# Heads of a two-layer encoder: queries and keys made as token rows and turned by transposing transfers

## The chip, the cores and the metric

The kernel runs on one core of a Trainium2 chip. The metric is the device time of one execution in microseconds, the median of the runs shown. Five engines work beside each other, each with its own queue of instructions: TensorE (PE) multiplies matrices and writes into PSUM (8 banks of 512 f32 columns), VectorE (DVE) and ScalarE (ACT) read PSUM, GpSimd (POOL) works on SBUF alone, SyncE (SP) issues transfers. They are ordered against each other by semaphores only.

## The reference

`x` is (8, 512, 128): 8 batches of 512 tokens. Four sublayers follow each other, each on normalised rows and each added to `x`:

```python
x = x + _L0_attn_ref(_layernorm(x), ...)     # one head, scores times a Gaussian mask
x = x + _L0_ffn_ref(_layernorm(x), ...)      # 16 experts, the best one of each token, with a capacity
x = x + _L1_attn_ref(_layernorm(x), W_qkv)   # one head
x = x + _L1_ffn_ref(_layernorm(x), ...)      # the part that the change touches
```

The last begins with an attention of 16 heads, 8 columns each, over the 512 tokens of a batch:

```python
q = (src @ Wq + bq).reshape(B, T, N_HEAD, HEAD_DIM)
k = (src @ Wk + bk).reshape(B, T, N_HEAD, HEAD_DIM)
v = (src @ Wv + bv).reshape(B, T, N_HEAD, HEAD_DIM)
scores = jnp.einsum('bqhd,bkhd->bhqk', q, k) * scale
probs = jax.nn.softmax(scores, axis=-1)
attn = jnp.einsum('bhqk,bkhd->bqhd', probs, v).reshape(B, T, D_MODEL)
attn = attn @ Wo + bo
x = _layer_norm(src + attn, ln1_g, ln1_b)
```

and goes on with 4 experts, one for each token.

## The kernel before

The stages run one after the other: one head with mask (`one_head_*`, names A), 16 experts (`first_*`), one head (`one_head_*`, names C1), the heads (`heads_*`, names M), the 4 experts (`second_*`). The change touches the heads and the end of C1, where the first batch's head queries and keys (`hq`, `hk`) are already made.

**The heads.** The 16 heads of a batch are worked in G = 4 groups of 4; a group is numbered n = 4 b + g, b from 0 to 7. Queries and keys are kept as sums of two f16 numbers (hi and lo). Head j of the group lies on rows 32 j to 32 j + 31: `qs1` holds (hi, hi, lo) of the 8 query columns in its rows 0 to 23, and row 24 for the maximum; `ks` holds (hi, lo, hi) and a one in row 24. A product over those 32 rows gives the scores of the head in nearly f32.

**Scores twice.** The unit S (n, p), p from 0 to 7, multiplies queries (128 tokens) with all 512 keys for two heads, into a pair of banks (`score`, L913); VectorE takes the maximum of each row, negated, into `mrow` (`row_max`, L1078). There are two such pairs of banks, so a score waits for the maximum two scores before it. The unit q2 (n) then turns the 4 x 128 maxima of the group by products with the unit matrix (L988) on top of a copy of `qs1` (L990); ScalarE copies the sum to `qs2` (L1046). So `qs2` has the negated maximum in row 24, and the unit T (n, k), k from 0 to 15, multiplies keys (128) with all 512 queries, already shifted, into one of three banks (`turned`, L924). ScalarE takes the exponential (L1029), and four such tiles go into the product with the values (`mix`, L938).

**The order** is written out by hand in `units(u)`: step u has the two T of its place, and the S that comes LEAD steps ahead. S (n, 7) stands at u = 8 n + 7 - LEAD, T (n, 0) at u = 8 n; q2 (n) stands at u = 8 n - 2. TensorE, ScalarE and VectorE all go through the same list, each doing its part. Beside them stand, once per batch: xT, Q, K, V (turned rows, queries, keys and values of the next batch, at steps 1, 3, 4 and 8 of a batch), BT, AT, WO (the outcome of the batch before) and, in batches 2, 4, 6 and 7, RK (the routing of the rows that are done, with VectorE's `choose` and `place`).

**The split and the spread.** Q and K come with channels on partitions. ScalarE adds the bias into `qT`, `kT` (L1035, L1039); GpSimd's `split` (L1240, L1242) makes hi and lo; SP's `spread_pieces` (L1301) moves them by 24 transfers of 32 KB a batch to their rows in `qs1` and `ks`, which were filled with zeros and ones at the start. `score` waits for all 24 of its batch. GpSimd goes on from `split` to `normalised` (rows of a later batch), `dispatch` (rows to the experts) and `norm1` (rows of the batch before).

Of the kernel before, what the change touches and what calls it, by code (L numbers as in the profile page):

```python
# [12 lines left out]
ALU = mybir.AluOpType  # L13
# [38 lines left out]
for name, width in (("q0", D), ("k0", D), ("v0", D), ("o0", D), ("g0", E0), ("q1", D), ("k1", D), ("v1", D),  # L52
                    ("qh", D), ("kh", D), ("vh", D), ("oh", D), ("ident", D), ("gauss", S), ("bq0", 1), ("bk0", 1),
                    ("bv0", 1),
                    ("bqh", 1), ("bkh", 1), ("bvh", 1), ("one24", 1)):
    WCOL[name] = (at, at + width)
    at += width
# [4 lines left out]
for name, width in (("bo0", D), ("bg0", T * E0), ("rev0", E0), ("boh", D), ("g1", D), ("b1", D),  # L62
                    ("g2", D), ("b2", D), ("rw", D), ("rb", 1), ("iota", P), ("iota256", U1), ("tile", NT), ("place", 1)):
# [10 lines left out]
def build(nc, x_in, w_in, r_in, c_in, pack0_in, pack1_in, out):  # L74
# [5 lines left out]
    with ctx:  # L80
# [109 lines left out]
        qhi = sb("qhi", [P, S], F16)  # L190
        qlo = sb("qlo", [P, S], F16)
        khi = sb("khi", [P, S], F16)
        klo = sb("klo", [P, S], F16)
        ks = sb("ks", [P, 2, G, S], F16)
        qs1 = sb("qs1", [P, 2, G, S], F16)
        qs2 = sb("qs2", [P, 2, S], F16)
        mrow = sb("mrow", [P, 2, T, P], F16)
# [3 lines left out]
        atT = sb("atT", [P, 2, PAIR])  # L201

# [9 lines left out]
        READY = 8  # L212
# [62 lines left out]
        def one_head_pe(pe, s, layer, out_product):  # L275
# [157 lines left out]
        def one_head_act(act, s, bq, bv):  # L433
# [23 lines left out]
            def head_copy(name):  # L457
# [3 lines left out]
                else:  # L461
                    nc.scalar.activation(hq if name == "q" else hk, bank[3][:, :], ACT.Identity, bias=W(f"b{name}h")
                                         ).then_inc(s["h" + name], 1)
# [358 lines left out]
        LEAD = 11  # L822
# [4 lines left out]
        TURNS = {"T", "xT", "Q", "K", "V", "q2", "AT"}  # L827
# [4 lines left out]
        def units(u):  # L832

            if u < 0:
# [3 lines left out]
                if u == -2:  # L838
                    at.append(("q2", 0, 0))
# [21 lines left out]
            if i == 6 and n + 1 < B * G:  # L861
                at.append(("q2", n + 1, 0))
# [26 lines left out]
        SPREAD = 24 * 16  # L889

        def heads_pe(pe):
# [12 lines left out]
            def score(unit):  # L904
                _, n, p = unit
                if p == 0 and n % G == 0:
                    pe.wait_ge(s["spread"], SPREAD * (n // G + 1))
                first = ring_s(unit)
                t, par, g = p // 2, n // G % 2, n % G
                for a in range(2):  # L910
                    j = 2 * (p % 2) + a
                    rows = slice(32 * j, 32 * j + 32)
                    ins = nc.tensor.matmul(bank[first + a], qs1[rows, par, g, t * P:(t + 1) * P], ks[rows, par, g, :],  # L913
# [3 lines left out]
            def turned(unit):  # L917
                _, n, k = unit
                if k == 0:
                    pe.wait_ge(s["t_free"], T_NO["q2", n, 0] + 1)  # L920
# [3 lines left out]
                nc.tensor.matmul(x, ks[rows, n // G % 2, n % G, c * P:(c + 1) * P], qs2[rows, n % 2, :],  # L924
# [19 lines left out]
            def do(unit):  # L944
# [71 lines left out]
        def heads_act(act):  # L1016
            s = M

            def do(unit):
# [12 lines left out]
                elif kind == "Q":  # L1032
                    if b > 1:
                        act.wait_ge(s["q_split"], b)
                    ins = nc.scalar.activation(qT[:, :], x, ACT.Identity, bias=W("bqh"))  # L1035
                elif kind == "K":
                    if b > 1:
                        act.wait_ge(s["k_split"], b)
                    ins = nc.scalar.activation(kT[:, :], x, ACT.Identity, bias=W("bkh"))  # L1039
# [5 lines left out]
                elif kind == "q2":  # L1045
                    ins = nc.scalar.copy(qs2[:, b % 2, :], x)  # L1046
# [180 lines left out]
        def heads_pool(p):  # L1227
# [3 lines left out]
            def split(b):  # L1231

                if b > 0:
                    p.wait_ge(s["spread"], SPREAD * b)
# [445 lines left out]
```

## Time and profile before

| | us |
|---|---|
| median of 3 runs (849.27 to 851.43) | 849.79 |
| the profiled execution, its own time | 852.22 |
| its span in the profile | 850.4 |
| a batch of the heads | 44.6 |

The profile is one execution. Busy times of an engine are sums over instructions; the chain of waits follows the last instruction back to what released it, and so shows which work ended last at each place.

### The profile page before, as it was taken

The numbers are of one execution on the slowest core, as the hardware profiler recorded it, in microseconds if no ns is written. First come the engines' busy times: TensorE is split into PE (matmuls) and PEld (weight loads), VectorE is DVE, ScalarE is ACT, GpSimd is POOL, SyncE is SP. The second block draws the span as 40 slices with busy tenths as digits, with TensorE's granted clock in tenths as the row PEclk, the third lists the DMA queues.
The fourth block names the chain that finished last, engine by engine and source line by source line (L and its number), as shares of the span: only waits on it lengthen the run. The fifth ranks groups of instructions, "written<-read, shape, count | busy, mean of one in ns | idle before, by whom it ended". The sixth has DMA issues, their size and how long they took to land.

```text
span 850.4 us, 16033 instructions
## 1 busy us (share of the span) xinstructions
PE 709.1 (83%) x5752; PEld 416.1 (49%) x5752; DVE 582.5 (68%) x1331; ACT 505.6 (59%) x1102; POOL 366.0 (43%) x398
## 2 busy tenths in 40 slices
PE   2999887399839999699999999999999999179990
PEld 1566665289717777333333333333333333068880
DVE  2467777233226764879898989898998993527772
ACT  0454453033206565279898988988898988046660
POOL 5165676800087754230333336231712243217774
PEclk9999999599959999779999999999999999689995
DMA  4998000157410000000000002000201010258750
GB/s 156 345 421 361 13 13 25 46 151 223 136 37 25 16 6 31 8 24 15 27 14 21 19 14 76 8 32 1 89 1 39 2 52 13 94 163 233 236 160 24
DMA packets 39006, 71.70 MB, mean 84 GB/s; under 512 B 5637, under 2 KB 29182, under 8 KB 36368
## 3 DMA queue, kind: packets, MB, share of 16 engines
q1 hardware_dynamic: 33984, 59.80, 21.1%
q0 software_dynamic: 4800, 9.82, 3.5%
q8 instruction: 46, 0.75, 0.4%
q10 hardware_dynamic: 144, 1.06, 0.4%
q14 instruction: 32, 0.26, 0.1%
HBM read 33.82 MB, written 31.68 MB: 77 GB/s over the span
## 4 chain that ended last, share of the span: by engine, by line
PE 49%; DVE 22%; issue 11%; ACT 8%; POOL 5%; DMA 3%; SPq 0%; POOLq 0%; ACTq 0%; DVEq 0%
DVE mrow L1078 13%; PE psum L938 8%; PE psum L361 6%; PE psum L384 6%; ACT shared L1029 6%; PE psum L924 4%; PE psum L753 4%; PE psum L765 3%; PE psum L371 3%; POOL out L1480 2%; PE psum L319 2%; PE psum L348 1%; PE psum L913 1%; PE psum L960 1%; PE psum L964 1%
## 5 line engine op out<-in xcount | busy, mean ns | idle before, releaser
L1078 DVE TENSOR_REDUCE mrow<-psum 128x2 f16<-128x1024 f32 x256 | 298.9, 1222 | 29.4 <-PE psum L913 26.5
L1029 ACT ACTIVATE shared<-psum 128x512 f32<-128x512 f32 x512 | 267.0, 604 | 33.3 <-PE psum L924 28.3
L938 PE MATMUL psum<-shared,vh 128*32 128x256 f32 x2048 | 161.9, 395 | 0.0
L924 PE MATMUL psum<-qs,ks 32*128 32x512 f16 x512 | 135.0, 389 | 4.0 <-ACT shared L1029 3.6
L913 PE MATMUL psum<-ks,qs 32*128 32x512 f16 x512 | 101.0, 395 | 10.3 <-DVE mrow L1078 9.7
L924 PEld LDWEIGHTS psum<-qs,ks 32*128 32x128 f16 x512 | 39.8, 91 | 122.2 <-ACT shared L1029 82.7
L469 ACT ACTIVATE pr<-psum,nmax 128x512 f32<-128x512 f32 x64 | 44.0, 687 | 78.3 <-DVE nmax L568 77.1
L384 PEld LDWEIGHTS psum<-vv,pr 128*128 128x128 f32 x512 | 64.3, 191 | 16.4 <-issue 14.6
L938 PEld LDWEIGHTS psum<-shared,vh 128*32 128x32 f32 x2048 | 42.9, 109 | 59.5 <-issue 42.5
L384 PE MATMUL psum<-vv,pr 128*128 128x128 f32 x512 | 68.8, 278 | 0.0
L568 DVE TENSOR_REDUCE nmax<-psum 128x1 f32<-128x512 f32 x64 | 43.8, 684 | 32.8 <-PE psum L361 32.7
L1240 POOL CAST qhi<-qT 128x512 f16<-128x512 f32 x7 | 4.3, 609 | 143.1 <-ACT qT L1035 143.1
L681 POOL DMA_INDIRECT x_rows<-expert_rows,slot_all x32 | 32.6, 1019 | 71.3 <-DMA expert_rows<-yo 62.8
L1273 POOL DMA_INDIRECT slots<-x_rows,slot_all x32 | 31.7, 989 | 41.8 <-DVE slot_all L1138 33.2
L476 ACT COPY pr<-psum 128x512 f32<-128x512 f32 x64 | 36.5, 588 | 16.9 <-PE psum L371 16.9
L1480 POOL DMA_INDIRECT out<-yo,ids x38 | 41.8, 1099 | 9.8 <-issue 9.5
L1388 ACT ACTIVATE pr<-psum,shared 128x256 f32<-128x256 f32 x76 | 30.9, 470 | 21.8 <-PE psum L1349 21.8
L1349 PE MATMUL psum<-exT,shared 128*128 128x256 f32 x152 | 38.1, 395 | 5.4 <-DMA shared<-experts 3.9
L580 DVE SCALAR_TENSOR_TENSOR x_rows<-psum,rinv,x_rows 128x128 f32<-128x128 f32 x64 | 22.3, 349 | 26.8 <-PE psum L384 24.1
L371 PE MATMUL psum<-w_all,pr 128*128 128x128 f32 x256 | 39.6, 278 | 0.9 <-ACT pr L469 0.9
L804 DVE TENSOR_SCALAR pr<-psum,shared 128x256 f32<-128x256 f32 x32 | 14.0, 479 | 34.3 <-PE psum L753 34.3
L1362 PE MATMUL psum<-shared,pr 128*128 128x128 f32 x304 | 36.9, 275 | 0.0
(224 smaller groups left out, 1267.2 us busy)
## 6 DMA issues: line engine op xcount, KB each, us to landing
shared<-experts SPq DMA_DIRECT2D x35, 578.0 KB, 4.8
slots<-rg SPq DMA_DIRECT2D x17, 1040.0 KB, 27.1
rg<-slots SPq DMA_DIRECT2D x19, 260.0 KB, 3.0
x_rows<-x SPq DMA_DIRECT2D x8, 256.0 KB, 2.8
slots<-rg SPq DMA_DIRECT2D x2, 1024.0 KB, 6.1
rg<-slots SPq DMA_DIRECT2D x16, 128.0 KB, 2.3
expert_rows<-yo SPq DMA_DIRECT2D x16, 128.0 KB, 4.1
qs<-qhi SPq DMA_DIRECT2D x64, 32.0 KB
```

The source lines that it names most:

```text
L361: nc.tensor.matmul(bank[4 + t % 2][:, :], qT[:, t * P:(t + 1) * P], kT[:, :] if gated else xnT[:, :], start=True, stop=True).then_inc(s["s ...
L371: ins = nc.tensor.transpose(bank[6 + t % 2][:, c * P:(c + 1) * P], pr[:, t % 2, c * P:(c + 1) * P], W("ident"))
L384: ins = nc.tensor.matmul(bank[Z_BANK[t]][:, 0:D], prT[:, t % 2, c * P:(c + 1) * P], vv[:, c, :], start=(c == 0), stop=(c == T - 1))
L469: nc.scalar.activation(pr[:, t % 2, :], bank[4 + t % 2][:, :], ACT.Exp, bias=nmax[:, t:t + 1], accum_out=rsum[:, t:t + 1]).then_inc(s["p"], 1)
L568: nc.vector.tensor_reduce(nmax[:, t:t + 1], bank[4 + t % 2][:, :], AX, ALU.max, negate=True).then_inc(s["nmax"], 1)
L913: ins = nc.tensor.matmul(bank[first + a], qs1[rows, par, g, t * P:(t + 1) * P], ks[rows, par, g, :], start=True, stop=True)
L924: nc.tensor.matmul(x, ks[rows, n // G % 2, n % G, c * P:(c + 1) * P], qs2[rows, n % 2, :], start=True, stop=True).then_inc(s["t_full"], 1)
L938: ins = nc.tensor.matmul(MIX[32 * j:32 * j + 32, part], vh[:, n // G % 2, at:at + 32], ptm[:, m % 4, j, part], start=(n % 2 == 0 and c == ...
L1029: ins = nc.scalar.activation(ptm[:, m % 4, k % 4, :], x, ACT.Exp, scale=SCALE_H)
L1078: return nc.vector.tensor_reduce(mrow[:, n % 2, t, 32 * j + 24:32 * j + 57:32], pair, AX, ALU.max, negate=True)
L1349: ins = nc.tensor.matmul(bank[4 * (u % 2) + 1 + c // 2][:, (c % 2) * PAIR:(c % 2 + 1) * PAIR], w, exT[:, u % 2, :], start=True, stop=True)
L1480: nc.gpsimd.indirect_dma_start(out=out, out_offset=bass.IndirectOffsetOnAxis(ap=ids[:, u % NI, t:t + 1], axis=0), in_=yo[:, u % NX, t, :], ...
```

## The change

Queries and keys are made as token rows (tokens on partitions) in place of channels: `head_product` and the units Q and K multiply the turned rows, 128 tokens at a time, with the weights, and put the columns in the order group, token tile, channel (`by_group`). ScalarE only copies; GpSimd's `split` adds the bias, copies hi twice and writes lo, into rows `qrows` and `krows` in which each head has 32 columns (hi, hi, lo, 0 and hi, lo, hi, 1). A transposing transfer on SP's queue turns a whole batch of them (512 KB) into `qs1` and one into `ks`. `row_max` writes the negated maximum into column 24 of the head in `qrows`, and a transposing transfer (128 KB) turns the rows of the group, maxima and all, into `qs2`. The unit q2 is gone from TensorE and ScalarE; LEAD is 13 in place of 11.

```diff
+        qrows = sb("qrows", [P, 2, G, T, D], F16)
+        krows = sb("krows", [P, G, T, D], F16)
+        ks = sb("ks", [P, 2, G, T, P], F16)
+        qs1 = sb("qs1", [P, 2, G, T, P], F16)
         qs2 = sb("qs2", [P, 2, S], F16)
-        mrow = sb("mrow", [P, 2, T, P], F16)
...
+        def by_group(ap, t):
+
+            return ap.rearrange("p (g t c) -> p g t c", g=G, t=T)[:, :, t, :]
...
             def head_product(name):
                 pe.wait_ge(s["hx"], 1)
-                nc.tensor.matmul(bank[3][:, :], W(name + "h"), hx, start=True, stop=True).then_inc(s["h" + name + "_ps"], 1)
+                for t in range(T):
+                    ins = nc.tensor.matmul(by_group(bank[3], t), hx[:, t * P:(t + 1) * P], W(name + "h"),
+                                           start=True, stop=True)
+                ins.then_inc(s["h" + name + "_ps"], 1)
...
-        LEAD = 11
+        LEAD = 13
...
-                if u == -2:
-                    at.append(("q2", 0, 0))
...
-            if i == 6 and n + 1 < B * G:
-                at.append(("q2", n + 1, 0))
...
                 if p == 0 and n % G == 0:
-                    pe.wait_ge(s["spread"], SPREAD * (n // G + 1))
+                    pe.wait_ge(s["q_in"], 16 * (n // G + 1))
+                    pe.wait_ge(s["k_in"], 16 * (n // G + 1))
...
                 if k == 0:
-                    pe.wait_ge(s["t_free"], T_NO["q2", n, 0] + 1)
+                    pe.wait_ge(s["q2_in"], 16 * (n + 1))
...
                 elif kind in ("Q", "K"):
                     pe.wait_ge(s["t_free"], T_NO["xT", b, 0] + 1)
-                    ins = nc.tensor.matmul(x, W("qh" if kind == "Q" else "kh"), xnT[:, :], start=True, stop=True)
+                    for t in range(T):
+                        ins = nc.tensor.matmul(by_group(x, t), xnT[:, t * P:(t + 1) * P],
+                                               W("qh" if kind == "Q" else "kh"), start=True, stop=True)
...
-                elif kind == "q2":
-                    pe.wait_ge(s["s_free"], S_NO["S", b, 7] + 1)
-                    for t in range(T):
-                        nc.tensor.matmul(x[:, t * P:(t + 1) * P], mrow[:, b % 2, t, :], C("ident"),
-                                         start=(t == 0), stop=False)
-                    ins = nc.tensor.matmul(x, C("ident"), qs1[:, b // G % 2, b % G, :], start=False, stop=True)
...
                     if b > 1:
                         act.wait_ge(s["q_split"], b)
-                    ins = nc.scalar.activation(qT[:, :], x, ACT.Identity, bias=W("bqh"))
+                    ins = nc.scalar.copy(qT[:, :], x)
...
-                elif kind == "q2":
-                    ins = nc.scalar.copy(qs2[:, b % 2, :], x)
...
-                return nc.vector.tensor_reduce(mrow[:, n % 2, t, 32 * j + 24:32 * j + 57:32], pair, AX, ALU.max, negate=True)
+                return nc.vector.tensor_reduce(qrows[:, n // G % 2, n % G, t, 32 * j + 24:32 * j + 57:32], pair, AX, ALU.max,
+                                               negate=True)
...
             def split(b):
 
-                if b > 0:
-                    p.wait_ge(s["spread"], SPREAD * b)
-                for name, src, hi, lo in (("q", qT[:, :] if b else hq, qhi, qlo), ("k", kT[:, :] if b else hk, khi, klo)):
+                for name, src in (("q", qT[:, :] if b else hq), ("k", kT[:, :] if b else hk)):
...
-                    nc.gpsimd.tensor_copy(hi[:, :], src).then_inc(s[name + "_hi"], 1)
-                    p.wait_ge(s[name + "_hi"], b + 1)
-                    nc.gpsimd.tensor_tensor(lo[:, :], src, hi[:, :], ALU.subtract).then_inc(s[name + "_split"], 1)
+                    if name == "q" and b >= 2:
+                        p.wait_ge(s["q2_in"], 16 * G * (b - 1))
+                    if name == "k" and b >= 1:
+                        p.wait_ge(s["k_in"], 16 * b)
+                    rows = (qrows[:, b % 2, :, :, :] if name == "q" else krows[:, :, :, :]).rearrange(
+                        "p g t (j c) -> p (g t j) c", c=32)
+                    step = DH if name == "q" else 2 * DH
+                    at = 2 * DH if name == "q" else DH
+                    src4 = src.rearrange("p (g t c) -> p g t c", g=G, t=T)
+                    bias = R(f"b{name}h").rearrange("p (g c) -> p g c", g=G).unsqueeze(2).broadcast_to([P, G, T, D // G])
+                    lines["gpsimd"](nc.gpsimd.tensor_tensor(src4, src4, bias, ALU.add))
+                    src8 = src.rearrange("p (a d) -> p a d", d=DH)
+                    if name == "q":
+                        nc.gpsimd.memset(rows[:, :, 3 * DH:3 * DH + 1], 0.0)
+                    both = rows[:, :, 0:2 * step].rearrange("p a (h d) -> p a h d", h=2)[:, :, :, 0:DH]
+                    lines["gpsimd"](nc.gpsimd.tensor_copy(both, src8.unsqueeze(2).broadcast_to([P, T * NH, 2, DH])))
+                    nc.gpsimd.tensor_tensor(rows[:, :, at:at + DH], src8, rows[:, :, 0:DH], ALU.subtract
+                                            ).then_inc(s[name + "_split"], 1)
...
         def heads_sp(sp):
-            for b in range(B):
-                spread_pieces(sp, b, "q", qs1, (qhi, qhi, qlo))
-                spread_pieces(sp, b, "k", ks, (khi, klo, khi))
+            s = M
+
+            def turn_pieces(b):
+                sp.wait_ge(s["q_split"], b + 1)
+                sp.dma_start_transpose(qs1[:, b % 2, :, :, :].rearrange("p g t n -> p (g t) n"),
+                                       qrows[:, b % 2, :, :, :].rearrange("p g t c -> p (g t c)")).then_inc(s["q_in"], 16)
+                sp.wait_ge(s["k_split"], b + 1)
+                sp.dma_start_transpose(ks[:, b % 2, :, :, :].rearrange("p g t n -> p (g t) n"),
+                                       krows[:, :, :, :].rearrange("p g t c -> p (g t c)")).then_inc(s["k_in"], 16)
+
+            def turn_maxima(n):
+                sp.wait_ge(s["s_free"], S_NO["S", n, 7] + 1)
+                sp.dma_start_transpose(qs2[:, n % 2, :].rearrange("p (t n) -> p t n", t=T),
+                                       qrows[:, n // G % 2, n % G, :, :].rearrange("p t c -> p (t c)")).then_inc(s["q2_in"], 16)
+
+            sp.wait_ge(s["ones"], 1)
+            turn_pieces(0)
+            for n in range(B * G):
+                turn_maxima(n)
+                if n % G == 1 and n // G + 1 < B:
+                    turn_pieces(n // G + 1)
```

Beside this, VectorE's fill of `mrow` at the start is gone (READY 7 for 8), GpSimd fills `qrows` with zeros and `krows` with zeros and ones where it filled `qs1` and `ks`, and the weights of queries and keys keep their columns in order.

## Rows read from the trace of the kernel before

**Rows 1.** The page: busy time, share of the span and instructions of each engine.
```profile
PE 709.1 (83%) x5752; PEld 416.1 (49%) x5752; DVE 582.5 (68%) x1331; ACT 505.6 (59%) x1102; POOL 366.0 (43%) x398
```
**Rows 2.** Windows, one batch: length, busy time (instructions) of each engine, clock, DMA.
```profile
core 0: us, PE busy (x) PEld busy (x) DVE busy (x) ACT busy (x) POOL busy (x), PEclk, DMA share, GB/s
410.00:454.60 44.60, 42.65 (x443) 15.90 (x443) 40.59 (x47) 39.71 (x85) 13.94 (x14) 1.00 0.06 19
```
**Rows 3.** The chain of waits, batches 1 to 7 of the heads, by line.
```profile
by line: DVE mrow L1078 29.7%; PE psum L938 16.9%; ACT shared L1029 12.5%; PE psum L924 9.6%; issue 5.8%; PE psum L996 3.0%; PE psum L913 2.6%; PE psum L960 2.3%; PE psum L964 2.3%; PE psum L988 2.0%; DVE stats L1102 2.0%; PE psum L1001 1.9
```
**Rows 4.** Timeline of VectorE: start, length, instructions; idle before. Last row batch 2.
```profile
413.44 1.23 DVE L1078 TENSOR_REDUCE mrow<-psum 128x2 f16<-128x1024 f32 x1 [1.81 <-PE psum L913]
...
420.37 5.00 DVE L1078 TENSOR_REDUCE mrow<-psum 128x2 f16<-128x1024 f32 x4 [0.65 <-PE psum L913]
...
438.98 9.24 DVE L1078 TENSOR_REDUCE mrow<-psum 128x2 f16<-128x1024 f32 x8 [0.23 <-PE psum L913]
448.68 3.49 DVE L1078 TENSOR_REDUCE mrow<-psum 128x2 f16<-128x1024 f32 x3 [0.46 <-PE psum L913]
...
483.59 8.02 DVE L1078 TENSOR_REDUCE mrow<-psum 128x2 f16<-128x1024 f32 x7 [0.23 <-PE psum L913]
```
**Rows 5.** The chain of waits in order of time, batch 1: start, length.
```profile
410.91 1.13 PE psum L960 x2
...
415.12 0.33 PE psum L988 x4
415.45 0.22 PE psum L990
...
418.31 1.09 PE psum L964 x8
...
429.73 4.52 DVE mrow L1078 x4
...
437.40 0.40 PE psum L988 x4
```
**Rows 6.** Timeline, the lead, batch 0 and the last steps: VectorE and ScalarE.
```profile
355.70 9.19 DVE L1078 TENSOR_REDUCE mrow<-psum 128x2 f16<-128x1024 f32 x8 [0.99 <-PE psum L913]
...
379.16 30.98 DVE L1078 TENSOR_REDUCE mrow<-psum 128x2 f16<-128x1024 f32 x27 [0.86 <-PE psum L913]
...
708.45 5.01 ACT L1029 ACTIVATE shared<-psum 128x512 f32<-128x512 f32 x10
```
**Rows 7.** Timeline of SP's issues of the spreading transfers, batch 1.
```profile
419.22 1.37 SPq L1301 DMA_DIRECT2D qs<-qhi  x2
```
**Rows 8.** Timeline of ScalarE, batch 1 and the start of batch 2.
```profile
408.70 0.59 ACT L1055 COPY otm<-psum 128x512 f32<-128x512 f32 x1
...
410.13 0.73 ACT L1035 ACTIVATE qT<-psum,w_all 128x512 f32<-128x512 f32 x1
...
433.37 0.60 ACT L1055 COPY otm<-psum 128x512 f32<-128x512 f32 x1
...
453.31 0.59 ACT L1055 COPY otm<-psum 128x512 f32<-128x512 f32 x1
```
**Rows 9.** Timeline of GpSimd: a fill at the start, then batches 1 and 2.
```profile
3.38 0.33 POOL L1550 MEMSET vh<- 128x128 f32 x1
...
434.72 1.28 POOL L1259 TENSOR_TENSOR x_rows<-x_rows,r_all 128x512 f32<-128x512 f32 x1
...
457.43 0.61 POOL L1240 CAST khi<-kT 128x512 f16<-128x512 f32 x1
458.12 1.16 POOL L1242 TENSOR_TENSOR klo<-kT,khi 128x512 f16<-128x512 f32 x1
```
**Rows 10.** The page: transfers by issue, KB each, median us from issue to landing.
```profile
shared<-experts SPq DMA_DIRECT2D x35, 578.0 KB, 4.8
...
rg<-slots SPq DMA_DIRECT2D x16, 128.0 KB, 2.3
```
**Rows 11.** Timeline, end of the layer before: GpSimd's key cast, the first scores.
```profile
331.60 0.61 POOL L1240 CAST khi<-otm 128x512 f16<-128x512 f32 x1 [6.34 <-ACT otm L462]
...
347.57 0.40 PE L913 MATMUL psum<-ks,qs 32*128 32x512 f16 x4 [0.45 <-DVE x_rows L580]
```

More of the change, by code:

```diff
@@ L54 @@
                     ("bv0", 1),
-                    ("bqh", 1), ("bkh", 1), ("bvh", 1), ("one24", 1)):
+                    ("bvh", 1)):
     WCOL[name] = (at, at + width)
@@ L62 @@
 for name, width in (("bo0", D), ("bg0", T * E0), ("rev0", E0), ("boh", D), ("g1", D), ("b1", D),
-                    ("g2", D), ("b2", D), ("rw", D), ("rb", 1), ("iota", P), ("iota256", U1), ("tile", NT), ("place", 1)):
+                    ("g2", D), ("b2", D), ("rw", D), ("bqh", D), ("bkh", D), ("rb", 1), ("iota", P), ("iota256", U1), ("tile", NT), ("place", 1)):
     RCOL[name] = (at, at + width)
@@ L210, in __missing__ @@
                 return self[name]
-        READY = 8
+        READY = 7
         consts = sem("consts_loaded")
@@ L461, in head_copy @@
                 else:
-                    nc.scalar.activation(hq if name == "q" else hk, bank[3][:, :], ACT.Identity, bias=W(f"b{name}h")
-                                         ).then_inc(s["h" + name], 1)
+                    nc.scalar.copy(hq if name == "q" else hk, bank[3][:, :]).then_inc(s["h" + name], 1)
             def exp(it, t, first):
@@ L912, in score @@
                     rows = slice(32 * j, 32 * j + 32)
-                    ins = nc.tensor.matmul(bank[first + a], qs1[rows, par, g, t * P:(t + 1) * P], ks[rows, par, g, :],
+                    ins = nc.tensor.matmul(bank[first + a], qs1[rows, par, g, t, :], ks[rows, par, g, :, :],
                                            start=True, stop=True)
@@ L923, in turned @@
                 rows = slice(32 * j, 32 * j + 32)
-                nc.tensor.matmul(x, ks[rows, n // G % 2, n % G, c * P:(c + 1) * P], qs2[rows, n % 2, :],
+                nc.tensor.matmul(x, ks[rows, n // G % 2, n % G, c, :], qs2[rows, n % 2, :],
                                  start=True, stop=True).then_inc(s["t_full"], 1)
@@ L1038, in do @@
                         act.wait_ge(s["k_split"], b)
-                    ins = nc.scalar.activation(kT[:, :], x, ACT.Identity, bias=W("bkh"))
+                    ins = nc.scalar.copy(kT[:, :], x)
                 elif kind == "V":
@@ L1293, in heads_pool @@
             dispatch(len(ROUNDS) - 1)
-        def spread_pieces(queue, b, name, dst, pieces):
-            queue.wait_ge(M[name + "_split"], b + 1)
-            for j in range(4):
-                for piece, src in enumerate(pieces):
-                    at = 32 * j + DH * piece
-                    queue.dma_start(dst[at:at + DH, b % 2, :, :], src[32 * j:32 * j + 32, :]).then_inc(M["spread"], 16)
-        def heads_sp(sp):
-            for b in range(B):
-                spread_pieces(sp, b, "q", qs1, (qhi, qhi, qlo))
-                spread_pieces(sp, b, "k", ks, (khi, klo, khi))
+        def heads_sp(sp):
+            s = M
[16 more added lines that the diff above has]
+                    turn_pieces(n // G + 1)
         def second_sp(sp, s):
@@ L1524, in _ @@
             nc.vector.memset(rg[:, :, :, 2 * D:], float(PAD)).then_inc(ready, 1)
-            nc.vector.memset(mrow[:, :, :, :], 0.0).then_inc(ready, 1)
             v.wait_ge(consts, 48)
@@ L1553, in _ @@
             one_head_pool(p, A, R("bo0"))
[L1555 to L1557 removed]
+            nc.gpsimd.memset(qrows[:, :, :, :, :], 0.0)
+            lines["gpsimd"](nc.gpsimd.memset(krows[:, :, :, :], 0.0))
+            nc.gpsimd.memset(krows[:, :, :, 3 * DH::32], 1.0).then_inc(M["ones"], 1)
             deviations, normalised = heads_norm_pool(p)
@@ L1589, in lay_out @@
     w = np.zeros((P, WTOT), f)
-    spread = [(4 * g + j) * DH + d for j in range(4) for d in range(DH) for g in range(G)]
     mixed = [(4 * (2 * u + s) + j) * DH + e for u in range(2) for j in range(4) for s in range(2) for e in range(DH)]
@@ L1603, in lay_out @@
     put("v1", x["L1_attn_W_qkv"][2 * D:3 * D, :].T)
-    put("qh", x["L1_ffn_Wq"][:, spread])
-    put("kh", x["L1_ffn_Wk"][:, spread])
+    put("qh", x["L1_ffn_Wq"])
+    put("kh", x["L1_ffn_Wk"])
     put("vh", x["L1_ffn_Wv"])
@@ L1634, in lay_out @@
     row("rw", x["L1_ffn_router_w"][:, 0])
+    row("bqh", x["L1_ffn_bq"])
+    row("bkh", x["L1_ffn_bk"])
     row("rb", x["L1_ffn_router_b"])
```

17 lines of the change are left out of this document (1 added, 16 removed).

## The prediction

> **What bounds the kernel now.** I read the page first, then the windows, the chain and the timelines of the heads, the only part that the change touches. The page says that VectorE is busy 582.5 us of 850.4 [rows 1]; that is an average over stages, so it decides nothing. One batch of the heads takes 44.6 us, and in it VectorE is busy 40.59, ScalarE 39.71 and TensorE 42.65 [rows 2]: three engines near their limit, passing work in a ring. The chain of waits over the heads says the same: VectorE's maxima (L1078) have 29.7%, the mixing products (L938) 16.9%, ScalarE's exponentials (L1029) 12.5%; of the work that goes, L988 has 2.0% [rows 3]. So taking out work pays only where VectorE isn't the last to finish, and never more than VectorE's idle time, 44.6 - 40.59 = 4.0 us a batch. VectorE's timeline shows where it idles: 1.81 us behind the K product, 0.65 behind V, 0.23 and 0.46 behind the two later q2 products of the batch [rows 4]. In a batch with a routing block (2, 4, 6 and 7 by the order in `units`) VectorE has more to do, and in its later half only the 0.23 is left [rows 4].
>
> **What goes: the turned-maximum product (q2), 32 times.** It is four 128-column products (L988), a 512-column product (L990) and a ScalarE copy (L1046). In the chain of batch 1 its products stand for 0.33 + 0.22 = 0.55 us in the batch's first group and, with 0.40 for the four, for 0.40 + 0.22 = 0.62 in the third and, alike, the fourth; ScalarE's copy lies beside TensorE's next mixing product. In the second group VectorE's 4.52 us of maxima end later, so q2 is worth nothing there [rows 5]. A batch without a routing block (1, 3, 5) gains 0.55 + 0.62 + 0.62 = 1.79 us. One with it gains 0.55 + 0.23 = 0.78, since no more idle is left. Batch 0 I count at nothing: its maxima run mostly without a gap, as in the lead [rows 6]. Sum: 3 x 1.79 + 4 x 0.78 = 8.5 us.
>
> **What goes: the 24 spreading transfers of a batch.** Two of them take SP 1.37 us [rows 7], 0.70 each with the gap, so some 17 us a batch, hidden behind the batch before. Worth nothing.
>
> **What changes on TensorE and ScalarE.** Q and K become four products of 128 columns in place of one of 512. V has that form today: 1.09 us in the chain, against 1.13 for K [rows 5]. Nothing. The bias leaves ScalarE: the activation into qT takes 0.73 us, a plain copy of that shape 0.59 [rows 8], and the former is on the way to K: 7 x 0.14 = 1.0 us gained.
>
> **What comes: LEAD 13 for 11.** Two more scores run ahead of the first turned product. VectorE takes 9.19 / 8 = 1.15 us for each, and nothing else works then [rows 6]: +2.3. In return two more of the last steps are without maxima, where ten exponentials take 5.01, a step 1.00, in place of 1.15 [rows 6]: -0.3. Cost 2.0 us.
>
> **What comes: GpSimd's longer split.** For each of q and k: a bias add against a broadcast row (1.28 us, as L1259), a copy of 1024 elements (twice the cast's 0.61 = 1.22) and a subtraction (1.16) [rows 9]; with a small fill and the gaps 4.0 for q and 3.75 for k, against 1.8 each. The copies have runs of 8 elements, which no row shows; 128 single elements take 0.33 [rows 9], so 128 runs hardly add more than that. Q's activation ends at 410.9 [rows 8], so in the times of batch 1 the splits end near 414.8 and 418.5. Behind them on GpSimd wait the normalising of the next batch and the residual norm, needed a batch or tens of us later. Nothing.
>
> **What comes: the turning transfers, two of 512 KB a batch and 32 of 128 KB.** No row shows a transposing transfer; this is the unknown on which the case turns. Below: a plain transfer of 128 KB lands in 2.3 us and one of 578 KB in 4.8 [rows 10]; with 0.70 of issue that is 3.0 and 5.5. Above: if turning goes by pieces at the pace of today's spreads (32 KB each 0.70 us), 4 x 0.70 + 2.3 = 5.1 us for a group's maxima and 16 x 0.70 + 2.3 = 13.5 for a batch's queries. I take 3.0 and 5.5, since the row nearest in size and in being one instruction is the plain one.
>
> Cover for a group's maxima: the last score of group n stands six steps ahead of its first turned product. A score waits for the maximum two scores before it (the ring has two pairs), so the maximum is done two steps later and four steps are left. The copies of the mixed pairs stand 16 steps apart: 408.70, 433.37 and 453.31 [rows 8], so a step is 24.67 / 16 = 1.54 us in the first half of a batch and 19.94 / 16 = 1.25 in the second, and the cover is 6.2 and 5.0 us. 3.0 fits, with 2 us over; 5.1 is just the edge. If the cover goes, TensorE stands at the first turned product, in order, and behind it the next scores and mixes, so ScalarE and after one held pair VectorE too: what is late is then paid 31 times.
>
> The two pages of the Trainium skill that bear on this pull apart, and nothing above hangs on them. "VectorE: DVE Perf Modes", section The three transpose paths, gives 1309 ns for a 128x128 two-byte transpose by DMA; if that scaled with blocks, a group's maxima would take 5.2 us and a batch's queries 20.9, both estimates from that page. "Advanced Engine Details and Errata", section X-Bar Transpose, expects transposes nearly as fast as plain copies, which would leave the sum as it is.
>
> SP's order is the second place. It issues group 4b+1's maxima, then waits for q's and k's split, and the maxima of 4b+2 stand behind both. Those maxima are ready at u = 32b+12, about 424.1, and needed at 32b+16, about 430.3 (steps of 1.54 from 408.70, which is u = 32b+2). With 5.5 us the k piece lands at 418.5 + 5.5 = 424.0 and the maxima at 427.1: nothing is late. At the start the first score leaves at 347.57, released by VectorE's last row of the layer before, and hk is cast at 331.60 [rows 11], so k lands at 331.6 + 3.75 + 5.5 = 340.9: covered, and at 13.5 late by 1.3, once.
>
> **Sum.** -8.5 - 1.0 + 2.0 = -7.5 us. The profiled execution took 852.22 us (span 850.4), so 844.7 in its own terms; it lies 2.4 above the median of the runs, 849.79, and the forecast is 849.8 - 7.5 = 842.3. Own range: if q2's time comes back only as VectorE's two gaps, 3 x 0.69 + 4 x 0.23 = 3.0 less 2.0 gives 848.8; if every batch but the first gains 1.79, 12.5 + 1.0 - 2.0 gives 838.3.
>
> **Rivals.** *No difference: q2 was hidden.* VectorE still has its 40.6 us a batch, and the 1.81 behind K stays; only its two gaps return, and LEAD takes them: 848.8. For it: VectorE leads the chain. Against it: in the chain q2 stands with full 0.55 to 0.62 between two TensorE pieces.
>
> *Slower: the batch's pieces hold up the queue.* Turning at the spreads' pace, SP issues q at 414.8 to 426.0 and k to 437.2, and the maxima of 4b+2 land at 437.2 + 5.1 = 442.3 where 430.3 wants them: 12 us late, seven times, +84, so 926. It decides from the point where both pieces together hold the queue past 430.3 - 3.0, 12.5 us after 414.8. For it: the present transfers do go at that pace, and two-byte elements are turned. Against it: one instruction replaces 12 issues.
>
> *Slower still: the transfers become the bound.* A batch turns 2 x 512 + 4 x 128 KB = 1.5 MB; below 1.5 MB in 44.6 us (34 GB/s) nothing can hide it. From rows, the slowest transfer is the spreading, 32 KB in 0.70 us, 46 GB/s [rows 7], so such a pace must be under all that this trace shows; at half of it, 23 GB/s, a batch takes 67 us, 8 x 22 = 176 more, and 1020. By the Trainium skill, "VectorE: DVE Perf Modes", section The three transpose paths, it would be 48 x 1.309 = 63 us a batch, an estimate, and 8 x 18 = 147 more.
>
> **Chances.** Forecast 0.58; no difference 0.13; pieces in the way, or maxima somewhat late each group (0.5 us beyond the cover is 31 x 0.5 = 15) 0.17; the transfers as the bound 0.12. A measurement of this kernel can tell 0.3% from no change, 2.5 us (its runs span 849.27 to 851.43). Faster by more than that 0.58, within it 0.13, slower 0.29. The range goes from 837 to 920: it leaves out the bound case, part of the other slow one and little below.
>
> **What would show it.** Right: L988, L990 and L1046 are gone; VectorE's gaps behind the third and fourth group's q2 are gone and that behind K is still there; turned products wait for ScalarE, never for a transfer; 128 KB turned lands in 3 to 4 us; the first turned product comes 2 us later. Wrong: TensorE idle ahead of the first turned product of each group with a transfer as releaser, or only at group 4b+2. Then the size of the transfer's price is what failed; if batches 1, 3 and 5 don't shrink by 1.8 us though nothing waits, it is the reading of the chain.

## The result and the profile after

The changed kernel takes 847.68 us, the median of 17 executions (845.39 to 849.93), beside 850.54 for the kernel before on the same chip (17 executions, 848.88 to 853.69): a ratio of 0.9968, 95% interval 0.9958 to 0.9978. That is 2.9 us less, where 7.5 were forecast. The profiled execution took 848.89 us, with a span of 847.1 in place of 850.4.

**What came as forecast.** The page's busy times, answering [rows 1], and a window of one batch, answering [rows 2] (same columns):

```profile
PE 700.4 (83%) x5688; PEld 421.2 (50%) x5688; DVE 580.6 (69%) x1330; ACT 490.2 (58%) x1070; POOL 393.9 (47%) x423
```
```profile
410.26:453.45 43.19, 41.07 (x436) 16.20 (x435) 40.37 (x47) 37.74 (x81) 17.52 (x17) 1.00 0.24 38
```

TensorE lost 9 us of work and ScalarE 15; the batch shrank by 1.4 us and VectorE is now busy 40.37 of its 43.19. The chain of waits over the same stretch says so too, against [rows 3]: VectorE's maxima went from 29.7% to 39.1%, and no line of q2 is left.

```profile
by line: DVE qrows L1070 39.1%; PE psum L936 16.1%; ACT shared L1023 9.9%; PE psum L922 9.2%; issue 4.3%; PE psum L959 2.4%; PE psum L964 2.3%; PE psum L995 1.9%; DVE stats L1095 1.9%; PE psum L911 1.8%; PE psum L990 1.6%; DVE x_rows L1091 
```

VectorE's timeline of batch 1, answering [rows 4] (start, length, line and operation, idle before and its releaser): the gap behind K is still there (1.72 for 1.81), the one behind V too; behind the third and fourth group's q2 there was 0.23 and 0.46, and now 21 maxima run without a gap.

```profile
413.62 1.23 DVE L1070 TENSOR_REDUCE qrows<-psum 128x2 f16<-128x1024 f32 x1 [1.72 <-PE psum L911]
...
420.36 5.00 DVE L1070 TENSOR_REDUCE qrows<-psum 128x2 f16<-128x1024 f32 x4 [0.68 <-PE psum L911]
...
429.64 23.93 DVE L1070 TENSOR_REDUCE qrows<-psum 128x2 f16<-128x1024 f32 x21
453.85 1.23 DVE L1070 TENSOR_REDUCE qrows<-psum 128x2 f16<-128x1024 f32 x1 [0.29 <-PE psum L911]
```

The transposing transfers, on which the case seemed to turn, from the list of transfers by issue (count, median us from issue to landing), SP's timeline, and what TensorE's turned products (L922) waited for (us, times):

```profile
qs<-qrows SPq DMA_TRANSPOSE x40, 2.3
ks<-krows SPq DMA_TRANSPOSE x8, 3.7
```
```profile
414.92 1.62 SPq L1306 DMA_TRANSPOSE qs<-qrows  x1
418.49 1.71 SPq L1309 DMA_TRANSPOSE ks<-krows  x1
422.89 1.19 SPq L1314 DMA_TRANSPOSE qs<-qrows  x1
```
```profile
  ACT shared L1023: 78.8, 190
...
  DMA qs<-qrows: 0.8, 2
```

A group's maxima (128 KB) land 2.3 us after the issue begins, a batch's keys (512 KB) after 3.7, where 3.0 and 5.5 were taken. (The 2.3 and 4.8 of [rows 10] run from the start of the issue too, so the forecast added 0.70 of issue once too often.) TensorE waited for them 0.8 us in the whole run. The split on GpSimd ended at 414.9 and 418.5, to a tenth as forecast:

```profile
413.73 1.16 POOL L1247 TENSOR_TENSOR qrows<-qT,qrows 128x512 f16<-128x512 f32 x1
...
417.30 1.16 POOL L1247 TENSOR_TENSOR krows<-kT,krows 128x512 f16<-128x512 f32 x1
```

**Where the time went.** ScalarE's copies of the mixed pairs are the milestones again, as in [rows 8]; batch 1 runs from the first to the last of these, 43.19 us for 44.61:

```profile
408.94 0.59 ACT L1047 COPY otm<-psum 128x512 f32<-128x512 f32 x1
...
410.38 0.63 ACT L1029 COPY qT<-psum 128x512 f32<-128x512 f32 x1
...
452.13 0.59 ACT L1047 COPY otm<-psum 128x512 f32<-128x512 f32 x1
```

| stretch | before | after | measured | forecast |
|---|---|---|---|---|
| start to the first maximum | 348.96 | 349.45 | +0.5 | 0 |
| first maximum to the second copy (lead, batch 0) | 59.74 | 59.49 | -0.25 | +2.3 |
| batches 1, 3, 5 | 44.61, 45.18, 45.07 | 43.19, 43.17, 43.18 | -5.3 | -5.8 |
| batches 2, 4, 6 (routing) | 45.94, 45.93, 45.30 | 46.31, 45.37, 44.72 | -0.8 | -2.8 |
| batch 7 to the last copy | 40.45 | 39.60 | -0.85 | -1.2 |
| **heads** | **372.22** | **365.03** | **-7.2** | **-7.5** |
| last copy to the end | 129.22 | 132.62 | **+3.4** | 0 |

The first maximum comes at 346.7 to 350.0 us in the 14 profiles of this document, so +0.5 lies within that scatter. The heads gave what was forecast, with errors in the terms that nearly cancel, and 3.4 us were lost behind them, where the change edits nothing. Of these, 1.1 lie between the last copy and the last stage's turned rows (27.61 us for 26.53): in the chain the last products of the heads (L995, L999 after) take 0.61 and 0.87 us for 0.41 and 0.53, at the lower clock, and the routed rows' transfer 5.53 for 5.18. The other 2.3 are lost behind the turned rows. The last stage works in 19 units of 256 rows; for each, TensorE turns the rows and then makes eight products of 256 columns (L1349, L1365). TensorE's timeline at its start, before and after (turned rows, then the first two units' products; times as in the traces):

```profile
747.71 0.69 PE L1341 MATMUL psum<-w_all,rg 128*128 128x128 f32 x2 [14.14 <-DMA rg<-slots]
748.86 3.28 PE L1349 MATMUL psum<-exT,shared 128*128 128x256 f32 x8 [0.46 <-ACT exT L1379]
...
753.32 1.99 PE L1349 MATMUL psum<-exT,shared 128*128 128x256 f32 x8 [0.97 <-ACT exT L1379]
```
```profile
742.09 0.69 PE L1357 MATMUL psum<-w_all,rg 128*128 128x128 f32 x2 [14.47 <-DMA rg<-slots]
743.24 3.78 PE L1365 MATMUL psum<-exT,shared 128*128 128x256 f32 x8 [0.46 <-ACT exT L1395]
...
748.21 3.73 PE L1365 MATMUL psum<-exT,shared 128*128 128x256 f32 x8 [0.76 <-ACT exT L1395]
```

The second unit's eight products take 1.99 us at a granted clock of 1.00 (2.4 GHz) and 3.73 at 0.50 (1.2 GHz). In both kernels TensorE comes out of 14 us of idleness; before, the clock rises within the first unit's work, after, only behind the second's. So the third unit starts 11.7 us behind the turned rows in place of 9.4, GpSimd's first write of finished rows to the output (767.98 before, 764.61 after) 22.5 in place of 20.3, and from that write to the end both kernels take 82.5 us.

A smaller loss of the same kind lies in batch 2, whose routing block makes VectorE late. TensorE, with less to do, waits 1.79 us ahead of the routing product (1.02 before), its clock falls, and the mixing products behind it take 1.08 us for eight in place of 0.64. Batches 4 and 6 have the same wait, and there the clock stays at 1.00, so the wait alone doesn't decide it. Batch 2, then batch 4:

```profile
492.50 0.21 PE L972 MATMUL psum<-oh,c_all 128*128 128x32 f16 x1 [1.79 <-DVE qrows L1070]
...
492.84 1.08 PE L936 MATMUL psum<-shared,vh 128*32 128x256 f32 x8
```
```profile
581.97 0.19 PE L972 MATMUL psum<-oh,c_all 128*128 128x32 f16 x1 [1.79 <-DVE qrows L1070]
...
582.29 0.64 PE L936 MATMUL psum<-shared,vh 128*32 128x256 f32 x8
```

### The profile page after: what moved, and what is told of

Same layout as the page of the kernel before. It is cut to its first block, busy times and chain, and to the rows that moved or that the text cites. A ratio compares the mean times of both kernels' runs of the same rounds, so it can differ in the third digit from the quotient of the medians.

```text
span 847.1 us, 15729 instructions
## 1 busy us (share of the span) xinstructions
PE 700.4 (83%) x5688; PEld 421.2 (50%) x5688; DVE 580.6 (69%) x1330; ACT 490.2 (58%) x1070; POOL 393.9 (47%) x423
## 4 chain that ended last, share of the span: by engine, by line
PE 46%; DVE 25%; issue 11%; ACT 7%; POOL 6%; DMA 3%; POOLq 0%; SPq 0%; ACTq 0%; DVEq 0%
DVE qrows L1070 16%; PE psum L936 7%; PE psum L365 6%; PE psum L388 6%; ACT shared L1023 5%; PE psum L922 4%; PE psum L756 3%; PE psum L768 3%; POOL out L1496 3%; PE psum L375 3%; PE psum L320 2%; PE psum L352 1%; PE psum L959 1%; PE psum L911 1%; PE psum L964 1%
## 5 line engine op out<-in xcount | busy, mean ns | idle before, releaser
L1070 DVE TENSOR_REDUCE qrows<-psum 128x2 f16<-128x1024 f32 x256 | 297.0, 1221 | 22.6 <-PE psum L911 21.3
L922 PE MATMUL psum<-qs,ks 32*128 32x512 f16 x512 | 141.9, 390 | 3.5 <-ACT shared L1023 3.4
L922 PEld LDWEIGHTS psum<-qs,ks 32*128 32x128 f16 x512 | 40.7, 91 | 113.0 <-ACT shared L1023 75.4
L1241 POOL TENSOR_TENSOR qT<-qT,r_all 128x512 f32<-128x512 f32 x7 | 8.9, 1274 | 131.0 <-ACT qT L1029 131.0
L1365 PE MATMUL psum<-exT,shared 128*128 128x256 f32 x152 | 40.4, 412 | 4.1 <-DMA shared<-experts 2.9
L911 PEld LDWEIGHTS psum<-ks,qs 32*128 32x128 f16 x512 | 24.2, 91 | 34.5 <-DVE qrows L1070 23.5
```

The lines of the kernel that those rows point to most:

```text
L911: ins = nc.tensor.matmul(bank[first + a], qs1[rows, par, g, t, :], ks[rows, par, g, :, :], start=True, stop=True)
L922: nc.tensor.matmul(x, ks[rows, n // G % 2, n % G, c, :], qs2[rows, n % 2, :], start=True, stop=True).then_inc(s["t_full"], 1)
L1070: return nc.vector.tensor_reduce(qrows[:, n // G % 2, n % G, t, 32 * j + 24:32 * j + 57:32], pair, AX, ALU.max, negate=True)
L1365: ins = nc.tensor.matmul(bank[4 * (u % 2) + 1 + c // 2][:, (c % 2) * PAIR:(c % 2 + 1) * PAIR], w, exT[:, u % 2, :], start=True, stop=True)
```

## The experiments

Theory: the heads gave 6 to 7 us, and the start of the last stage gave back 2 to 3.5 through TensorE's clock. Rival: the profile was an accident, and the heads gave only what the median shows. Each run's median, then its profile, in us:

| kernel | median; ratio to before, interval | heads | last copy to turned rows | turned rows to end | first two units' products |
|---|---|---|---|---|---|
| before | 850.54 | 372.22 | 26.53 | 102.69 | 3.28, 1.99 |
| after | 847.68; 0.9968 (0.9958 to 0.9978) | 365.03 | 27.61 | 105.01 | 3.78, 3.73 |
| e1, after again | 847.28; 0.9958 (0.9944 to 0.9972) | 365.24 | 27.48 | 105.75 | 3.78, 3.78 |
| e2, after, 17 products | 844.80; 0.9925 (0.9901 to 0.9950) | 365.22 | 27.63 | 105.02 | 3.78, 3.73 |
| e3, before, 17 products | 848.35; 0.9971 (0.9954 to 0.9987) | 372.08 | 27.27 | 101.92 | 1.99, 1.99 |
| e4, after, LEAD 12 | 862.28; 1.0131 (1.0106 to 1.0155) | 381.28 | 26.93 | 105.31 | 3.68, 1.99 |
| e5, after, 19 products | 844.21; 0.9931 (0.9914 to 0.9947) | 365.14 | 27.28 | 101.87 | 1.99, 1.99 |
| e6, before, 18 products | 848.60; 0.9979 (0.9967 to 0.9991) | 371.08 | 26.60 | 102.48 | 3.38, 1.99 |
| e7, after, LEAD 11 | 851.77; 1.0017 (0.9996 to 1.0038) | 368.66 | 26.68 | 102.82 | 3.19, 1.99 |
| e8, before, LEAD 13 | 852.73; 1.0034 (1.0011 to 1.0058) | 372.00 | 27.25 | 105.23 | 3.78, 3.78 |
| e9, before, no q2 | 846.91; 0.9945 (0.9922 to 0.9967) | 366.71 | 27.16 | 103.22 | 3.78, 1.99 |
| e10, e5 and one product in batch 2 | 845.54; 0.9938 (0.9919 to 0.9957) | 365.23 | 27.32 | 101.60 | 2.00, 1.99 |
| e11, after, LEAD 12, pairs swapped | 846.56; 0.9964 (0.9951 to 0.9977) | 366.93 | 26.57 | 103.22 | 3.78, 2.00 |
| e12, e11 and 19 products | 844.89; 0.9939 (0.9918 to 0.9960) | 366.58 | 26.83 | 101.82 | 1.99, 1.99 |

**e1, unchanged.** 

> The changed kernel once more, unchanged. Theory: the heads gave 6.5 us, but about 2.2 us are lost again at the start of the last stage, where TensorE comes out of an idle stretch and its first two groups of products took 3.8 and 3.7 us in the profile of after against 3.3 and 2.0 in that of before. Then this profile shows it again: both groups at 3.5 us or more, the last copy of mixed pairs at 714 to 715, about 847.7 us and a ratio near 0.997. Rival: that profile was one accident; then the second group takes 2.0 us here, the last copy of mixed pairs lies near 718, and the time is the same 847.7 because the heads gave only 3 us.

The profile repeats: heads 365.24, the last copy at 714.77, both units slow. The accident is out.

**e2 and e3, no idle TensorE ahead of the last stage.**

```diff
             heads_pe(pe)
+            for _ in range(12):
+                nc.tensor.matmul(MIX, W("ident"), W("gauss"), start=True, stop=True)
             second_pe(pe, X1)
```

and five of the same ahead of the last RK's waits. 

> The changed kernel with 17 products more on TensorE that nobody reads (5 ahead of the last routing product, 12 behind it, 512 columns each, about 1.13 us at 2.4 GHz), so that TensorE isn't idle ahead of the last stage. Theory: the stage's first groups of products take about 2.0 us each, some 3.5 us come back, about 844 us, ratio near 0.993. Rival (the start of the last stage is not what costs): within 1 us of the unchanged after, 847 to 848.5.

> The kernel before with the same 17 products. Theory: of its first two groups (3.3 and 2.0 us) only the first gets shorter, about 1.3 us back, 849.2 us; the distance between this and the changed kernel with the same 17 products is then the gain of the heads, 5 to 6.5 us. Rival: the distance stays at 3 us, and the heads gave no more than that.

TensorE's first turned rows and products, in e2 and in e3:

```profile
740.78 0.69 PE L1360 MATMUL psum<-w_all,rg 128*128 128x128 f32 x2 [2.61 <-DMA rg<-slots]
741.93 3.78 PE L1368 MATMUL psum<-exT,shared 128*128 128x256 f32 x8 [0.46 <-ACT exT L1398]
```
```profile
748.88 0.44 PE L1344 MATMUL psum<-w_all,rg 128*128 128x128 f32 x2 [2.09 <-DMA rg<-slots]
749.78 1.99 PE L1352 MATMUL psum<-exT,shared 128*128 128x256 f32 x8 [0.46 <-ACT exT L1382]
```

In e3 the clock stayed up, in e2 it fell in the 2.61 us that the filling left, and the stage took 105 us as ever. So e2's profile doesn't show the clock held. It is the slowest of its six executions, and the granted clock averaged over the whole execution was 0.934 in it and 0.936 to 0.940 in the other five, close to e5's below (0.937 to 0.940): those probably kept the clock up, which would fit a median 2.5 us under e1's (intervals that overlap), but no trace of them shows it. So the distance of 3.6 us between e2 and e3 isn't shown to be one of two kernels with the clock held.

**e5 and e6, filled further.** 14 products behind the heads in place of 12, and 13 in the kernel before. 

> The changed kernel with 19 products that nobody reads (5 ahead of the last routing product, 14 behind it). With 12 behind it 2.6 us of TensorE stood idle ahead of the last stage, and its first two groups of products still took 3.8 and 3.7 us there (granted clock 0.50); two more fill 2.0 of these 2.6. Theory: the clock now stays at its upper level, both groups take about 2.0 us, the stage from its first turned rows to the end takes about 102 us in place of 105 to 105.8, and the time is 2.5 to 3.5 us under that of the changed kernel, 844 or less, ratio near 0.992. Rival: the groups' products get shorter, but GpSimd's chain to the end doesn't, and the stage still takes 105 us.

> The kernel before with 18 products that nobody reads (5 and 13), both groups at 2.0 us as with 17. Theory: with the clock held up in both kernels, the distance of the changed one is what the heads gave, 6 to 7 us (first maximum to last copy of mixed pairs: 372.1 and 365.2 us in the profiles). Rival: 3 to 4 us, as between the kernels as they are.

TensorE in e5:

```profile
741.13 0.44 PE L1360 MATMUL psum<-w_all,rg 128*128 128x128 f32 x2 [0.52 <-DMA rg<-slots]
742.03 1.99 PE L1368 MATMUL psum<-exT,shared 128*128 128x256 f32 x8 [0.46 <-ACT exT L1398]
...
745.21 1.99 PE L1368 MATMUL psum<-exT,shared 128*128 128x256 f32 x8 [0.97 <-ACT exT L1398]
```

Both units at 1.99, the stage 101.87 in place of 105 to 105.8, and the whole kernel under e1 by 3.1 us in the medians, 2.3 by the ratios (3.1 by the ratio of the first measurement of after, 0.9968, whose interval lies wholly above e5's): the theory. In e6 the first unit was slow (3.38), against the expectation, yet the stretch behind the last copy took 129.1, as in e5 (129.15). The profiles of e5 and e6 lie 843.0 - 848.8 = -5.8 apart, all of it heads (-5.9); the medians -4.4, and with their intervals -2 to -6. That bears out the heads' gain. The heads of before took 372.1 to 372.2 us in two profiles and 371.1 in e6, and the traces say where most of that came from: the last 32 mixing products of batch 7 ran at the lower clock before (also after and in e1, e2, e3, e5, e7, e10: 3.4 to 3.6 us) and at the upper one in e6 (also in e4, e8, e9, e11, e12):

```profile
717.67 3.44 PE L938 MATMUL psum<-shared,vh 128*32 128x256 f32 x32
```
```profile
717.65 2.00 PE L938 MATMUL psum<-shared,vh 128*32 128x256 f32 x32
```

So 1.4 us of the heads are the clock's in either kernel, and heads are compared fairly only where these products agree, as in before and after.

**e8, the lead alone.** `LEAD = 13` in the kernel before. 

> The kernel before with LEAD 13 alone, all else as it was. By the prediction's term 2.0 us longer, 852.6, the first maximum to the last copy of mixed pairs 374.1 us in place of 372.1. Rival: the longer lead is made up for by the end of the first batch, and the time doesn't change (first copy of mixed pairs 40.7 us after the first maximum, as in both kernels).

First maximum to second copy: 61.40 for 59.74, so +1.66. The heads as a whole took 372.00, as without it, but 1.4 of what came back is the clock at the last 32 mixing products (2.00), so the lead cost about 1.2. And in this profile the kernel before has both units slow:

```profile
747.12 3.78 PE L1349 MATMUL psum<-exT,shared 128*128 128x256 f32 x8 [0.46 <-ACT exT L1379]
...
752.09 3.78 PE L1349 MATMUL psum<-exT,shared 128*128 128x256 f32 x8 [0.76 <-ACT exT L1379]
```

So the late clock doesn't need the changed code: this one has none of the new transfers, only its heads at another time. Over all 14 profiles the stretch from the turned rows to the end is 101.6 to 101.9 with no unit slow (4), 102.5 to 103.2 with the first slow (5), 105.0 to 105.8 with both (4). The one exception is e4, 105.3 with only the first slow: there TensorE stood 2.08 us for an expert's weights at 788.38, and the clock fell a second time (0.57 from 789 to 793).

**e9, q2 alone taken out.** In the kernel before the unit q2 is dropped from the order and `qs2` is filled once with zeros. 

> The kernel before without the turned-maximum products: the unit q2 and its copy are left out and qs2 stays at zero, so the shift by the maximum isn't applied and the turned products give zeros; everything else, the maxima and the spreads too, is done as before, with LEAD 11. The prediction's term: 8.5 us less over the heads (363.6 in place of 372.1 from the first maximum to the last copy of mixed pairs), the first batch as before, 1.8 in batches 1, 3 and 5, 0.8 in the others. Rival, read from the changed kernel (heads 7.0 less, LEAD 13 alone 1.7 more at the start): the first batch gains about 1.9 too, the batches with a routing block less than 0.8, 364 to 365 in all. In time 842 to 843 if the last stage takes 129.2 us behind the last copy, 845 to 846 if its products start at the lower clock (132.5).

The heads gave 5.5 us, less than either expectation. Batches 1, 3 and 5 took 43.3 (1.4 to 1.9 less, as forecast), the lead and batch 0 1.24 less, batch 7 2.6 less (1.4 of it the clock at its last 32 mixing products, 2.01 for 3.44); but batches 2, 4 and 6 took 46.77, 47.57 and 46.19, up to 1.6 more than with q2. Windows at batch 2's routing product (491.59, wait 1.79):

```profile
490.00:492.00 2.00, 0.41 (x13) 0.39 (x17) 1.97 (x4) 0.82 (x2) 0.00 (x0) 1.00 0.00 0
492.00:494.00 2.00, 2.00 (x20) 0.46 (x20) 1.90 (x7) 1.07 (x2) 0.00 (x0) 0.68 0.00 0
494.00:496.00 2.00, 2.00 (x16) 0.96 (x16) 1.68 (x2) 1.11 (x4) 0.00 (x0) 0.50 0.00 0
```

TensorE busy 0.41 of 2.00 us, then a clock of 0.68 and 0.50: here the work taken out returns as a wait and then costs more than it saved.

**e10, one product to fill that wait.** e5 and, ahead of the first RK, one 512-column product into the next turned bank. 

> The changed kernel with the 19 products of the last stage and one more in batch 2, ahead of the first routing product, where TensorE stood 1.8 us for VectorE and its clock fell to 0.56 for some 3 us (492.5 to 495.9). Theory: the clock holds there, batch 2 takes 45.4 us as batch 4 does, in place of 46.3, the heads 364.2, and the time is 0.9 under the kernel with 19 products, about 843.3. Rival: batch 2 is set by VectorE's maxima and routing, not by the clock, and stays at 46.3.

Batch 2 fell to 45.37 as expected, with a clock of 1.00, but batch 4 rose from 45.37 to 46.39, its clock now at 0.50 behind its own routing product:

```profile
492.00:494.00 2.00, 1.43 (x22) 0.64 (x21) 1.97 (x4) 0.00 (x0) 0.00 (x0) 1.00 0.00 0
```
```profile
582.00:584.00 2.00, 2.00 (x20) 0.31 (x12) 1.77 (x7) 0.76 (x2) 0.00 (x0) 0.50 0.00 0
```

That the lower clock cost batch 2 its 0.9 us is shown; why it fell in one of three equal waits isn't, and the product is no cure: heads 365.23, no gain.

**e7, e4, e11 and e12: the lead.** LEAD 11, LEAD 12, LEAD 12 with the pairs of heads in the other order, and that with 19 products.

```diff
-                    j = 2 * (p % 2) + a
+                    j = 2 * (1 - p % 2) + a
...
-                t, j = p // 2, 2 * (p % 2)
+                t, j = p // 2, 2 * (1 - p % 2)
```

> The changed kernel with LEAD 12 in place of 13. By the prediction's term LEAD costs 2.0 us for two steps, so one step less gives 1.0 back, 846.7 us, if the cover holds: three steps of 1.25 to 1.54 us, 3.75 to 4.6, against 1.2 of issue and 2.3 to landing. Rival: the cover is gone in the later halves of the batches; the turned products wait 0.5 us for their transfer in some 15 groups, and the time is 850 or more, with waits on the transfer of the maxima in the trace.

> The changed kernel with LEAD 11, as before. (LEAD 12 puts a step's scores on the same 32-row groups of TensorE as its turned products, 11 and 13 put them on the two others.) By the prediction's term LEAD 13 costs 2.0 us, so 845.5; in the trace the transfer of a group's maxima was issued 1.2 steps after its last score, which would leave 4.8 - 2 = 2.8 steps of 1.2 to 1.5 us, 3.3 us or more, for the 2.3 to 3.5 that it takes: hardly a wait. Rival: by the prediction's cover (maximum done two steps after the score) two steps are left, 2.4 to 3.0 us, TensorE waits up to 1 us in each group, and the time is 10 us or more longer, with waits on the transfer in the trace.

> The changed kernel with LEAD 12 and the two pairs of heads of a score step in the other order, so that a step's scores read the 32-row groups that its two turned products don't read, as with LEAD 11 and 13. Theory: the 15 us of LEAD 12 came from products that shared row groups; they go away, L911's two products take 0.39 us again, three steps of lead less the 1.2 that VectorE and the issue take still cover the transfer, and one step of lead saves about 0.8 us at the start: heads 364 to 366 us, time 846.5 to 847.5. Rival: the 15 us were the transfer's cover or VectorE's turn in the steps, and the time stays at 855 or more; or the cover is short, with TensorE's waits on the transfer (none with LEAD 13 but 0.8 us, 20 us with LEAD 11) at some 5 us and the time 1 to 3 us longer.

> The same with the 19 products that nobody reads ahead of the last stage. Theory: 3 us less than without them, 843.5 to 844.5, the last stage at 129 us behind the last copy. Rival: if the transfer's waits come back, 845 to 847.

With LEAD 11 the turned products waited for their transfer:

```profile
  DMA qs<-qrows: 20.2, 29
```

0.7 us each, the prediction's cover (two steps would be left) rather than the longer one of the expectation, but in the time only 4.5 us over e1 (5.0 by the ratios; the profiled execution, 848.55, lies 3.2 under the median). LEAD 12 was 15 us slower without one wait on a transfer. TensorE's scores between 400 and 700 us as a group (count, busy us, mean ns of one, idle before), LEAD 12, then with the pairs swapped:

```profile
L911 PE MATMUL psum<-ks,qs 32*128 32x512 f16 x414 | 119.1, 384 | 2.6 <-DVE qrows L1070 2.6
```
```profile
L911 PE MATMUL psum<-ks,qs 32*128 32x512 f16 x428 | 84.3, 390 | 3.7 <-DVE qrows L1070 3.7
```

Each product lasts the same, but the sum is 119.1 against 84.3: with the pairs swapped the scores overlap more with each other and the turned products. An even LEAD put a step's two scores on the 32 rows of its two turned products, and with the other pair the 15 us are gone at the same LEAD. The Trainium skill, "TensorE: Matmul & The Clock Gate", section Why this matters for your kernels, has small products run at once where each reads a row group of its own; the traces agree, 0.29 us of TensorE for a score against 0.20. With the pairs swapped 4.5 us of waits on the transfer are left and LEAD 12 saves 0.6 us at the start; in time it is the same as LEAD 13 (846.56 and 847.28), and so is e12 beside e5. The fastest version is e5, at 0.9931 of before, only by products that nobody reads.

## Why the prediction was wrong

**The step that failed** is the sum: "-8.5 - 1.0 + 2.0 = -7.5", set against the span as if all behind the heads moved up unchanged. The heads did give 7.2 in the profile; behind them 3.4 were lost. The trace of before had the sign of it, 14.14 us of idle TensorE ahead of the last stage and a first unit at 3.28 us, and the prediction didn't look there. e8 shows the loss without the rest of the change, e5 its removal. The failed step is thus a term put at nothing without a reason, the stretch behind the heads, which measured +3.4 us.

**Its terms.** q2 in the light batches: 1.79 forecast, with the bias 1.93; 1.4 to 2.0 measured: right. In batches with a routing block: 0.78 forecast, with the bias 0.92; 0.6 in batches 4 and 6, in batch 2 of after 0.4 lost, in e9 0.8 to 1.6 lost: mis-sized. Only VectorE's idle time was counted, not TensorE's wait at the routing product, which grew from 1.02 to 1.79, nor its clock, which fell behind that wait in batch 2 and in all three of e9. Batch 0: "I count at nothing"; the lead alone costs 1.66 up to the second copy (e8) and the change gains 0.25, so some 1.9 came from there. LEAD: +2.0 forecast, +1.66 at the start and about 1.2 over the heads (e8). The bias: 0.73 to 0.59 forecast for the copy into qT, 0.63 measured. That the heads came out within 0.3 us of the forecast is luck: these errors nearly cancel.

**The transfers**, the stated unknown: taken at 3.0 and 5.5, measured at 2.3 and 3.7; the rivals of a held-up queue and of a bound by transfers fall, as SP issued batch 1's pieces at 414.9 and 418.5 and the next maxima at 422.9. Of the two pages weighed, the trace agrees with "Advanced Engine Details and Errata", section X-Bar Transpose, of the Trainium skill: 128 KB turned in 2.3 us, as a plain transfer [rows 10]. The estimate of 5.2 us, which scaled the 1309 ns of the Trainium skill, "VectorE: DVE Perf Modes", section The three transpose paths, with the number of blocks, is refuted by the same row. **No difference: q2 was hidden** falls by the heads, not by the total.

**Open.** What decides whether the clock rises behind the first unit or the second isn't settled. It went with how early TensorE's clock was low: in the eight profiles without filling, the granted clock in the first 6 us behind the last copy was 0.76 to 0.77 in the three with both units slow (after, e1, e8) and 1.00 in the five with one (before, e4, e7, e9, e11). Why the changed kernel falls so early isn't shown. The two profiles do stand for their kernels, by the granted clock averaged over a whole execution: it was 0.921 to 0.926 in all 29 executions of after and e1 (0.922 and 0.923 in the profiled ones), and 0.930 to 0.936 in 71 of 77 executions of before beside the experiments (0.932 in the profile of before). The other six had 0.924 to 0.927 and took 853.0 to 855.4 us, the longest on their chips, so the kernel before probably has the loss at times; their traces weren't kept. In e8 it was 0.926 in the profiled execution and 0.928 or more in ten of the other eleven, so two slow units are probably not its rule. And e3 gained 2.5 us by its ratio where its profile, the slowest of its 12 executions, shows none. Whether fewer maxima in the routing batches would let the gain there through wasn't tried.

## What to carry to other kernels

Work taken from an engine that isn't the last pays only where the others can follow; elsewhere it turned into idle time here, and out of some idle stretches (1.79 us in batch 2, 14 us ahead of the last stage) TensorE came back at half its clock. So after a cut look at the next stretch behind it, and compare stage by stage, from milestone to milestone, not by the total. When two streams of small products share TensorE, look at which row groups stand beside each other before changing their distance.

## What was not expected of the hardware

- A turned transfer costs SP 1.19 us to issue (128 KB) and 1.4 to 1.6 (512 KB, medians of keys and queries), against 0.70 of a plain one of 32 KB [rows 7], and lands 2.3 and 3.7 us after the issue begins.
- A distance of 12 steps for 13 between scores and turned products cost 15 us, through shared 32-row groups.
- The same wait of 1.79 us at the routing product left the clock up in batches 4 and 6 and was followed by half the clock in batch 2; with a product put into that wait, batch 4 had the fall (e10).
- Much the same idleness ahead of the last stage, 14.1 to 14.8 us, was followed by one slow unit of products in five profiles (before, e4, e7, e9, e11) and by two in three (after, e1, e8).
